# The bias of a feed-forward layer as a nine-row product, and GELU read straight from PSUM

## The chip, the core and the metric

The kernel runs on one core of one Trainium2 chip. Its time is the device time of one execution in microseconds, given as the median of several runs. The profile is of one execution. TensorE (PE) multiplies matrices into PSUM, VectorE (DVE), ScalarE (ACT) and GpSimd (POOL) work on elements, and SyncE (SP) issues most of the transfers. Each engine takes its instructions in order.

## The reference

The input x has 8 sequences of 512 tokens of width 512. Four blocks are added to it one after the other. The change touches the last, a feed-forward block with ternary weights and 8-bit tokens:

```python
def bitlinear(x, W, b):
    w_scale = jnp.clip(jnp.mean(jnp.abs(W)), EPS, None)
    Wq = jnp.clip(jnp.round(W / w_scale), -1.0, 1.0) * w_scale
    x_scale = jnp.clip(jnp.max(jnp.abs(x), axis=-1, keepdims=True), EPS, None)
    xq = jnp.clip(jnp.round(x * (QB / x_scale)), -QB - 1.0, QB) * (x_scale / QB)
    return jnp.einsum('bnd,hd->bnh', xq, Wq) + b
h = bitlinear(layernorm(x), W1, b1)        # width 512 to 2048
h = jax.nn.gelu(h, approximate=False)
x = x + bitlinear(h, W2, b2)               # width 2048 to 512
```

Ahead of it in the same phase stands a gated attention (mLSTM) over eight heads of 64, and the rest of the expert block, whose results are scattered back to the tokens.

## The kernel before

The program has three phases: attention, experts, and the tail. Only the tail changes. It handles one sequence (four tiles of 128 tokens) at a time, in a software pipeline: while the attention part of sequence m runs, the feed-forward part of m - 1 and m - 2 runs too. For each engine an order is written out by hand: `PE_ORDER`, `DVE_ORDER`, `ACT_ORDER`, `POOL_ORDER`, `SP_ORDER`, each with a first part, a period used for sequences 1 to 6, and a rest. An item is (kind, n, offset): n is a tile or a pair of heads, the offset says which sequence relative to the period. The engines meet at semaphores only, so an item that waits holds back everything behind it in its own order.

The kinds that matter here, in the order of the data:

- SC adds the scattered expert results in PSUM (TensorE) and ADD takes them over with statistics (VectorE). LN 0 normalizes (ScalarE), XT transposes, XTC copies, G makes the gates, LOGS their logarithms (Abs, Exp, Ln on ScalarE), ROWS and COLS the decay terms.
- SCO, ST and MIX are the matmuls of a pair of heads. MASK, KS and XG prepare them on GpSimd, DEC is the Exp on ScalarE, PROD and STATE are VectorE's, POUT copies MIX out on ScalarE.
- SQ, NORM, HROOT, SCALE, ADDH, X3, ROOT and LN 1 normalize the heads, add them to x and normalize again.
- TOKENS finds the largest value of each token and its scale `xdeq`. RT rounds, XQ transposes the rounded tokens in bf16 into the PSUM ring `ff` of three banks, CTOK copies them to `xqT`.
- UP of a tile: four banks of 512 hidden values, four products of 128 rows each (L2042). EXPAND on VectorE reads each bank and writes bank x `xdeq` + b1 to `hid` in SBUF (L1859). GELU on ScalarE works on all 2048 in place (L1638). HSCALE takes the largest value of a token (VectorE), RH rounds (ScalarE, L1642), HT transposes (TensorE, two banks), CH copies to `hqT` (ScalarE, L1651; one buffer). DN multiplies down in 16 products (L2058) and FINISH adds to x (VectorE). ADDB adds b2 to x ahead of it (GpSimd), Y stores.

`NX` = 3 places hold x of a sequence from its load to the store of its result, `NH` = 3 places hold `hid` of a tile. ScalarE loads a table of functions when Exp, Ln or GELU is wanted and another set is in.

Of the kernel before, what the change touches and what calls it, by code (L numbers as in the profile page):

```python
# [1110 lines left out]
def tail_phase(nc, sems, A, scratch, out):  # L1111
# [49 lines left out]
    DVE_ORDER = ((("ADD", 0, 0), ("ADD", 1, 0), ("ADD", 2, 0), ("ADD", 3, 0), ("MOM", 0, 0), ("SHIFT", 0, 0),  # L1161
                  ("ROWS", 0, 0), ("COLS", 0, 0), ("STATE", 0, 0), ("PROD", 0, 0), ("ADD", 0, 1),
                  ("ADD", 1, 1), ("ADD", 2, 1), ("STATE", 1, 0), ("PROD", 1, 0), ("STATE", 2, 0),
                  ("ADD", 3, 1), ("MOM", 0, 1)),
                 (("PROD", 2, -1), ("HSCALE", 1, -2), ("PROD", 3, -1), ("STATE", 3, -1), ("EXPAND", 3, -2),
                  ("HSCALE", 2, -2), ("NORM", 0, -1), ("FINISH", 0, -2), ("SHIFT", 0, 0),
                  ("HSCALE", 3, -2), ("SCALE", 0, -1), ("FINISH", 1, -2), ("X3", 0, -1),
                  ("SHIFT", 1, -1), ("ROWS", 0, 0), ("TOKENS", 0, -1), ("COLS", 0, 0),
                  ("FINISH", 2, -2), ("FINISH", 3, -2), ("STATE", 0, 0), ("PROD", 0, 0),
                  ("EXPAND", 0, -1), ("EXPAND", 1, -1), ("ADD", 0, 1), ("ADD", 1, 1),  # L1170
                  ("HSCALE", 0, -1), ("ADD", 2, 1), ("EXPAND", 2, -1), ("STATE", 1, 0),
                  ("PROD", 1, 0), ("STATE", 2, 0), ("ADD", 3, 1), ("MOM", 0, 1)),
                 (("PROD", 2, -2), ("HSCALE", 1, -3), ("PROD", 3, -2), ("STATE", 3, -2), ("EXPAND", 3, -3),
                  ("HSCALE", 2, -3), ("NORM", 0, -2), ("FINISH", 0, -3), ("SHIFT", 0, -1),
                  ("HSCALE", 3, -3), ("SCALE", 0, -2), ("FINISH", 1, -3), ("X3", 0, -2),
                  ("SHIFT", 1, -2), ("ROWS", 0, -1), ("TOKENS", 0, -2), ("COLS", 0, -1),
                  ("FINISH", 2, -3), ("FINISH", 3, -3), ("STATE", 0, -1), ("PROD", 0, -1),
                  ("EXPAND", 0, -2), ("EXPAND", 1, -2), ("HSCALE", 0, -2), ("EXPAND", 2, -2),
                  ("STATE", 1, -1), ("PROD", 1, -1), ("STATE", 2, -1), ("PROD", 2, -1),
                  ("HSCALE", 1, -2), ("PROD", 3, -1), ("STATE", 3, -1), ("EXPAND", 3, -2),  # L1180
                  ("HSCALE", 2, -2), ("NORM", 0, -1), ("FINISH", 0, -2), ("HSCALE", 3, -2),
                  ("SCALE", 0, -1), ("FINISH", 1, -2), ("X3", 0, -1), ("SHIFT", 1, -1),
                  ("TOKENS", 0, -1), ("FINISH", 2, -2), ("FINISH", 3, -2), ("EXPAND", 0, -1),
                  ("EXPAND", 1, -1), ("HSCALE", 0, -1), ("EXPAND", 2, -1), ("HSCALE", 1, -1),
                  ("EXPAND", 3, -1), ("HSCALE", 2, -1), ("FINISH", 0, -1), ("HSCALE", 3, -1),
                  ("FINISH", 1, -1), ("FINISH", 2, -1), ("FINISH", 3, -1)))
    ACT_ORDER = ((("LN", 0, 0), ("LOADW", 0, 0), ("XTC", 0, 0), ("LOGS", 0, 0), ("LATER", 0, 0), ("DEC", 0, 0),
                  ("DEC", 1, 0), ("POUT", 0, 0), ("DEC", 2, 0), ("FLOOR", 0, 0), ("POUT", 1, 0),
                  ("DEC", 3, 0)),
# [9 lines left out]
                  ("CTOK", 0, -2), ("DEC", 0, -1), ("GELU", 0, -2), ("GELU", 1, -2), ("DEC", 1, -1),  # L1199
                  ("RH", 0, -2), ("POUT", 0, -1), ("DEC", 2, -1), ("CH", 0, -2), ("FLOOR", 0, -1),  # L1200
                  ("POUT", 1, -1), ("DEC", 3, -1), ("GELU", 2, -2), ("POUT", 2, -1), ("RH", 1, -2),
                  ("POUT", 3, -1), ("SQ", 0, -1), ("GELU", 3, -2), ("CH", 1, -2), ("RH", 2, -2),
                  ("RH", 3, -2), ("CH", 2, -2), ("LN", 1, -1), ("CH", 3, -2), ("RT", 0, -1),
                  ("CTOK", 0, -1), ("GELU", 0, -1), ("GELU", 1, -1), ("RH", 0, -1), ("CH", 0, -1),
                  ("GELU", 2, -1), ("RH", 1, -1), ("GELU", 3, -1), ("CH", 1, -1), ("RH", 2, -1),
                  ("RH", 3, -1), ("CH", 2, -1), ("CH", 3, -1)))
# [937 lines left out]
```

## Time and profile before

| | |
|---|---|
| median of 3 runs | 2046.35 us (2043.20 to 2050.53) |
| the profiled execution | 2044.19 us |
| its span, first to last instruction | 2042.5 us |
| mean granted TensorE clock | 0.937 of full speed |

A row of the profile names the line of the code, the engine, the tile written and the tiles read, the shape and the count. A granted clock of 1.00 is full speed. The engine waits name who was waited for. The chain is the work that ended last, followed back.

### The profile page before, as it was taken

To read this page: it belongs to the slowest core of one execution; us is meant where nothing else is said; L and a number is where in the kernel's file an instruction comes from. 1 tells how busy PE (TensorE), PEld (TensorE's weight loads), DVE (VectorE), ACT (ScalarE), POOL (GpSimd) and SP (SyncE) were. 2 spreads that over 40 slices of the span, in tenths; PEclk is the share of its full clock that TensorE was granted. 3 is DMA by queue.
4 is the path that set the end of the run, shared out by engine and by line. 5 is a ranking of instruction groups with operands and counts; after the bars stand their busy time and mean duration, and the time that the engine had idled before them with its cause. 6 is when DMAs were issued, how large, how long until landed. Compare 5 with 4: busy or idle time off the path is not lost. (4 is left out here: it accounts for less than half of the span.)

```text
span 2042.5 us, 40039 instructions
## 1 busy us (share of the span) xinstructions
PE 1749.6 (86%) x14608; PEld 1088.2 (53%) x14658; DVE 1334.3 (65%) x2641; ACT 1218.8 (60%) x2361; POOL 604.1 (30%) x1107
## 2 busy tenths in 40 slices
...
GB/s 236 137 130 87 148 103 153 131 97 152 101 131 173 87 167 125 114 135 96 125 71 94 200 162 374 408 296 260 116 118 209 131 117 211 129 117 159 82 26 31
DMA packets 167312, 303.19 MB, mean 148 GB/s; under 512 B 26128, under 2 KB 74320, under 8 KB 158800
## 3 DMA queue, kind: packets, MB, share of 16 engines
...
q14 instruction: 73, 0.60, 0.1%
...
## 5 line engine op out<-in xcount | busy, mean ns | idle before, releaser
L572 DVE TENSOR_REDUCE a_negmax<-a_score 128x1 f32<-128x512 f32 x512 | 347.1, 685 | 114.7 <-PE a_score L711 107.4
L453 ACT ACTIVATE a_prob<-a_score,a_negmax 128x512 f32<-128x512 f32 x512 | 353.7, 693 | 98.4 <-DVE a_negmax L572 98.0
L334 POOL DMA_DIRECT2D a_q_stack<-a_q_parts x512 | 251.2, 499 | 532.2 <-DVE a_q_parts L566 259.8
L711 PE MATMUL a_score<-a_k_stack,a_q_stack 128*128 128x512 f32 x512 | 358.1, 700 | 21.3 <-ACT a_prob L453 12.8
L719 PEld LDWEIGHTS a_turn<-a_ident,a_prob 128*128 128x128 f32 x2048 | 254.6, 141 | 137.3 <-issue 96.2
L719 PE MATMUL a_turn<-a_ident,a_prob 128*128 128x128 f32 x2048 | 309.9, 274 | 3.6 <-ACT a_perm L429 2.0
L342 DVE COPY a_probT<-a_turn 128x512 f32<-128x512 f32 x256 | 176.4, 689 | 201.9 <-PE a_turn L719 201.6
L342 ACT COPY a_probT<-a_turn 128x512 f32<-128x512 f32 x256 | 149.9, 586 | 251.1 <-PE a_turn L719 250.2
L711 PEld LDWEIGHTS a_score<-a_k_stack,a_q_stack 128*128 128x128 f32 x512 | 97.8, 191 | 138.3 <-issue 80.8
L2058 PE MATMUL c_ff<-c_w2T,c_hqT 128*128 128x512 bf16 x485 | 133.3, 431 | 44.3 <-ACT c_hqT L1651 42.1
L793 PE MATMUL a_work<-a_cT,a_Wk 128*128 128x512 f32 x256 | 132.4, 612 | 10.2 <-DMA a_Wk<-in_L_xattn_Wk 10.2
L740 PE MATMUL a_mix<-a_probT,a_v 128*32 128x128 f32 x4096 | 140.1, 278 | 0.1
L2042 PE MATMUL c_ff<-c_w1T,c_xqT 128*128 128x512 bf16 x489 | 114.1, 384 | 26.2 <-DVE c_hid L1859 12.4
L793 PE MATMUL a_work<-a_xT,a_Wq 128*128 128x512 f32 x256 | 134.6, 609 | 0.9 <-ACT a_xT L429 0.9
L793 PE MATMUL a_work<-a_Wo,a_attnT 128*128 128x512 f32 x256 | 131.5, 605 | 0.9 <-DVE a_attnT L590 0.9
L793 PE MATMUL a_work<-a_Wv,a_cT 128*128 128x512 f32 x256 | 131.6, 605 | 0.0
L740 PEld LDWEIGHTS a_mix<-a_probT,a_v 128*32 128x32 f32 x4096 | 105.1, 110 | 22.2 <-issue 21.6
L2058 PEld LDWEIGHTS c_ff<-c_w2T,c_hqT 128*128 128x128 bf16 x512 | 53.0, 108 | 116.1 <-issue 71.8
L453 ACT ACTIVATION_READ_ACCUMULATOR a_prob<-a_score,a_negmax 128x1 f32 x512 | 105.0, 205 | 0.0
L397 POOL TENSOR_TENSOR a_x<-a_x,a_bo 128x512 f32<-128x512 f32 x32 | 40.0, 1280 | 216.0 <-DMA a_x<-in_x 216.0
L1859 DVE SCALAR_TENSOR_TENSOR c_hid<-c_ff,c_xdeq,c_b 128x512 f32<-128x512 f32 x128 | 90.9, 747 | 15.1 <-PE c_ff L2042 9.0
L2042 PEld LDWEIGHTS c_ff<-c_w1T,c_xqT 128*128 128x128 bf16 x512 | 48.2, 99 | 84.6 <-DVE c_hid L1859 18.1
...
## 6 DMA issues: line engine op xcount, KB each, us to landing
a_k_stack<-a_k_parts SPq DMA_DIRECT2D x512, 64.0 KB, 2.7
a_q_stack<-a_q_parts POOLq DMA_DIRECT2D x512, 64.0 KB, 2.4
...
```

The source lines that it names most:

```text
L334: eng.dma_start(stack[kind][i * DH0:(i + 1) * DH0, M % 2, g, :].bitcast(F32), parts[kind][g * DH0:(g + 1) * DH0, part, :].bitcast(F32)).th ...
L342: copy(probT[:, U // HM % 2, U % HM, :, :], turn.bank(entries["P", U])[:, :].rearrange("p (k q) -> p k q", k=T)).then_inc(turn.free[entrie ...
L397: last = nc.gpsimd.tensor_tensor(x1[:, t, :], x1[:, t, :], bo[:, :], ALU.add)
L453: nc.scalar.activation(prob[:, U % 4, :], score.bank(U)[:, :], ACT.Exp, bias=negmax[:, u:u + 1], accum_out=sums[:, head_of(U), tile_of(U): ...
L572: nc.vector.tensor_reduce(negmax[:, U % UNITS:U % UNITS + 1], score.bank(U)[:, :], AX.X, ALU.max, negate=True).then_inc(max_ready, 1)
L711: nc.tensor.matmul(score.bank(U)[:, :], stack["Q"][:, M % 2, g, t * P:(t + 1) * P], stack["K"][:, M % 2, g, :], start=True, stop=True).the ...
L719: last = nc.tensor.transpose(turn.bank(j)[:, k * P:(k + 1) * P], prob[:, U % 4, k * P:(k + 1) * P], ident[:, :])
L740: last = nc.tensor.matmul(mix.bank(M)[g * DH0:(g + 1) * DH0, cols], v[:, b % 2, k, h * DH0:(h + 1) * DH0], probT[:, q % 2, g, k, :], start ...
L793: last = nc.tensor.matmul(work.bank(j)[:, :], lhsT_of(c), rhs_of(c), start=c == 0, stop=c == C - 1)
L1859: nc.vector.scalar_tensor_tensor(hidden(f, t)[:, k * 512:(k + 1) * 512], ff.bank(j)[:, :], xdeq[:, f % 2, t:t + 1], b1[:, k * 512:(k + 1) ...
L2042: last = nc.tensor.matmul(ff.bank(j)[:, :], xqT[:, c, cols(t)], w1T[:, c, k * 512:(k + 1) * 512], start=c == 0, stop=c == C - 1)
L2058: last = nc.tensor.matmul(ff.bank(j)[:, :], hqT[:, k, :], w2T[:, k, :], start=k == 0, stop=k == HC - 1)
```

## The change

1. The first feed-forward bias no longer goes through VectorE. The bank of UP gets a fifth product, of nine rows. Its weights are 1 / `xdeq` of each token, split in three bf16 parts, each three times; its moving operand is b1 split in three bf16 parts, in the nine pairings. So the bank holds the sum plus b1 / `xdeq`.
2. GELU reads the four banks from PSUM with `xdeq` as its scale, and writes `hid`. EXPAND is gone, and `hid_ready` and `gelu_ready` with it.
3. TOKENS also makes 1 / `xdeq` and its parts. XR (TensorE) transposes them, XRC (ScalarE) copies them to `inverse_rows`. The parts of b1 are made once, at the start of the tail, from 256 KB laid out on the host in place of a broadcast load.
4. `NX` is 4: the 8 KB per partition of the old b1 hold a fourth place for x.
5. The orders of TensorE, VectorE, ScalarE and GpSimd are written anew. SyncE's stays.

```diff
-    NX, NH = 3, 3
+    NX, NH = 4, 3
 ...
+                (("HT", 1, -2), ("DN", 0, -2), ("XT", 0, 0), ("G", 0, 0), ("DN", 1, -2), ("HT", 2, -2),
+                 ("HT", 3, -2), ("DN", 2, -2), ("SC", 1, 1), ("ROWS", 0, 0), ("SCO", 0, 0),
+                 ("DN", 3, -2), ("XR", 0, -1), ("XQ", 0, -1), ("ST", 0, 0), ("UP", 0, -1),
+                 ("UP", 1, -1), ("MIX", 0, 0), ("ST", 1, 0), ("SCO", 1, 0), ("SC", 2, 1),
+                 ("SC", 3, 1), ("UP", 2, -1), ("ST", 2, 0), ("SCO", 2, 0), ("MIX", 1, 0),
+                 ("SCO", 3, 0), ("ST", 3, 0), ("MIX", 2, 0), ("HT", 0, -1), ("MIX", 3, 0),
+                 ("SC", 0, 2), ("UP", 3, -1)),
 ...
+                 (("NORM", 0, -1), ("SHIFT", 0, 0), ("HSCALE", 3, -2), ("SCALE", 0, -1), ("FINISH", 0, -2),
+                  ("X3", 0, -1), ("FINISH", 1, -2), ("SHIFT", 1, -1), ("ROWS", 0, 0),
+                  ("TOKENS", 0, -1), ("COLS", 0, 0), ("FINISH", 2, -2), ("FINISH", 3, -2),
+                  ("STATE", 0, 0), ("PROD", 0, 0), ("ADD", 0, 1), ("ADD", 1, 1), ("HSCALE", 0, -1),
+                  ("HSCALE", 1, -1), ("STATE", 1, 0), ("PROD", 1, 0), ("ADD", 2, 1), ("ADD", 3, 1),
+                  ("STATE", 2, 0), ("PROD", 2, 0), ("MOM", 0, 1), ("PROD", 3, 0), ("STATE", 3, 0),
+                  ("HSCALE", 2, -1)),
 ...
+                 (("POUT", 2, -1), ("CH", 0, -2), ("POUT", 3, -1), ("SQ", 0, -1), ("GELU", 3, -2), ("LN", 0, 0),
+                  ("RH", 2, -2), ("XTC", 0, 0), ("CH", 1, -2), ("RH", 3, -2), ("LOGS", 0, 0),
                   ("CH", 2, -2), ("LN", 1, -1), ("LATER", 0, 0), ("CH", 3, -2), ("RT", 0, -1),
+                  ("XRC", 0, -1), ("CTOK", 0, -1), ("DEC", 0, 0), ("GELU", 0, -1), ("GELU", 1, -1),
+                  ("FLOOR", 0, 0), ("POUT", 0, 0), ("DEC", 1, 0), ("RH", 0, -1), ("GELU", 2, -1),
+                  ("DEC", 2, 0), ("POUT", 1, 0), ("DEC", 3, 0), ("RH", 1, -1)),
 ...
+                  (("KS", 0, 0), ("MASK", 0, 0), ("XG", 0, 0), ("ADDB", 0, -1), ("KS", 1, 0), ("KS", 2, 0),
+                   ("MASK", 1, 0), ("XG", 1, 0), ("XG", 2, 0), ("MASK", 2, 0), ("MASK", 3, 0),
+                   ("KS", 3, 0), ("XG", 3, 0), ("ROOT", 0, 1), ("HROOT", 0, 0), ("ADDH", 0, 0),
+                   ("ROOT", 1, 0)),
 ...
-                        sp.dma_start(b1[:, :], A["L1_ffn_b1"].partition_broadcast(P)).then_inc(ff_bias_in, 16)
 ...
+                act.dma_start(b1_full, A["ffn_b1"]).then_inc(b1_in, 16)
 ...
+                def copy_inverse(f):
+                    if f > 0:
+                        wait_full(act, "UP", f - 1, T - 1, UP_JOBS - 1)
+                    j = job["XR", f, 0]
+                    ff.wait_full(act, 0, j)
+                    nc.scalar.copy(inverse_rows[:, :], ff.bank(j)[:, :].bitcast(BF16)[:, 0:S]).then_inc(ff.free[j % 3], 1)
 ...
                 def gelu(f, t):
-                    act.wait_ge(hid_ready, f * T + t + 1)
-                    nc.scalar.activation(hidden(f, t), hidden(f, t), ACT.Gelu).then_inc(gelu_ready, 1)
+                    act.wait_ge(xdeq_ready, f + 1)
+                    q = f * T + t - NH
+                    if q >= 0:
+                        act.sem_inc(act_parted, 1)
+                        wait_full(act, "HT", q // T, q % T, HT_JOBS - 1)
+                    for k in range(UP_JOBS):
+                        j = job["UP", f, t] + k
+                        ff.wait_full(act, 0, j)
+                        nc.scalar.activation(hidden(f, t)[:, k * 512:(k + 1) * 512], ff.bank(j)[:, :], ACT.Gelu,
+                                             scale=xdeq[:, f % 2, t:t + 1]).then_inc(ff.free[j % 3], 1)
 ...
+                dve.wait_ge(const, 2)
+                for k in range(3):
+                    step(nc.vector.tensor_reduce(thirds[:, k:k + 1], ident[:, :].rearrange("p (q r) -> p q r", r=FG)[:, :, k:9:3], AX.XY, ALU.add))
+                dve.wait_ge(b1_in, 16)
+                step(nc.vector.tensor_copy(b1_rows[:, :], b1_full))
 ...
+                nc.vector.scalar_tensor_tensor(b1_rows[:, :], b1_rest, thirds[:, 2:3], b1_sum, ALU.mult, ALU.add).then_inc(b1_ready, 1)
 ...
+                    dve.sem_inc(xdeq_ready, 1)
+                    if m > 0:
+                        wait_full(dve, "XR", m - 1, 0)
+                    spread = lambda k: inverse[:, k, :].unsqueeze(2).unsqueeze(3).to_broadcast([P, T, UP_JOBS, 3])
+                    step(nc.vector.reciprocal(inverse[:, 0, :], xdeq[:, m % 2, :]))
+                    for k in range(2):
+                        step(nc.vector.tensor_copy(inverse_cols[:, :, :, 3 * k:3 * k + 3], spread(k)))
+                        step(nc.vector.tensor_tensor(inverse[:, k + 1, :], inverse[:, k, :], inverse_cols[:, :, 0, 3 * k], ALU.subtract))
+                    nc.vector.tensor_copy(inverse_cols[:, :, :, 6:9], spread(2)).then_inc(inverse_ready, 1)
 ...
+                def turn_inverse(f):
+                    pe.wait_ge(inverse_ready, f + 1)
+                    j = job["XR", f, 0]
+                    ff.wait_free(pe, 0, j)
+                    for t in range(T):
+                        last = nc.tensor.transpose(ff.bank(j)[:, :].bitcast(BF16)[:, cols(t)], inverse_cols[:, t, :, :].rearrange("p k r -> p (k r)"), identb[:, :])
+                    last.then_inc(ff.full[j % 3], 1)
 ...
                         for c in range(C):
-                            last = nc.tensor.matmul(ff.bank(j)[:, :], xqT[:, c, cols(t)], w1T[:, c, k * 512:(k + 1) * 512],
-                                                    start=c == 0, stop=c == C - 1)
+                            nc.tensor.matmul(ff.bank(j)[:, :], xqT[:, c, cols(t)], w1T[:, c, k * 512:(k + 1) * 512],
+                                             start=c == 0, stop=False)
+                        rows = slice(k * FG, k * FG + 9)
+                        last = nc.tensor.matmul(ff.bank(j)[:, :], inverse_rows[rows, cols(t)], b1_rows[rows, :], start=False, stop=True)
                         last.then_inc(ff.full[j % 3], 1)
```

## Rows read from the trace of the kernel before

**Rows 1.** The page: busy us, share of the span and instructions of each engine

```profile
PE 1749.6 (86%) x14608; PEld 1088.2 (53%) x14658; DVE 1334.3 (65%) x2641; ACT 1218.8 (60%) x2361; POOL 604.1 (30%) x1107
```

**Rows 2.** The chain that ended last, from 1400 us: start, us, what

```profile
1464.48 8.28 PE c_ff L2042 x31
...
1770.53 1.11 ACT c_xqT L1633
...
1927.76 4.69 PE c_ff L2042 x21
```

**Rows 3.** Timeline of the last stretch: start, us, instructions, idle before

```profile
1996.78 9.66 PE L2042 MATMUL c_ff<-c_w1T,c_xqT 128*128 128x512 bf16 x43 [1.87 <-ACT c_xqT L1633]
```

**Rows 4.** The chain, last stretch

```profile
2034.57 3.63 PE c_ff L2058 x16
```

**Rows 5.** Timeline of ScalarE in one interval: start, us, instructions, idle before

```profile
1693.30 2.12 ACT L1633 ACTIVATE c_xqT<-c_ff,c_unoff 128x1024 bf16<-128x1024 int16 x2 [1.45 <-PE c_ff L1927]
...
1724.34 1.28 ACT L1638 ACT_TABLE_LOAD   x1
1725.63 1.91 ACT L1638 ACTIVATE c_hid<-c_hid 128x2048 f32<-128x2048 f32 x1
...
1732.91 0.66 ACT L1559 COPY c_hraw<-c_mix 128x260 f32<-128x260 f32 x2 [2.84 <-PE c_mix L2020]
```

**Rows 6.** Windows: length, then PE, PEld, DVE, ACT, POOL busy, clock, DMA

```profile
1695.42:1733.57 38.15, 35.91 (x307) 23.33 (x311) 33.87 (x59) 22.85 (x27) 22.39 (x35) 1.00 0.69 230
1733.57:1771.64 38.07, 27.75 (x307) 16.99 (x309) 26.49 (x69) 32.39 (x40) 15.73 (x34) 0.96 0.24 76
```

**Rows 7.** Waits of TensorE, 1643.1 to 1719.8: total us, times, longest

```profile
PE c_ff L2058 <- ACT c_hqT L1651: 4.3, 3, 2.8
PE c_ff L1927 <- ACT c_hqT L1651: 3.4, 1, 3.4
PE c_ff L2042 <- DVE c_hid L1859: 1.6, 1, 1.6
```

**Rows 8.** Instructions by shape, 1643.1 to 1719.8: busy us, mean ns, idle before

```profile
L1859 DVE SCALAR_TENSOR_TENSOR c_hid<-c_ff,c_xdeq,c_b 128x512 f32<-128x512 f32 x16 | 11.3, 746 | 1.2 <-PE c_ff L2042 0.4 <-DVE c_state L1795 0.3 <-DVE c_stats L1703 0.2
...
L1642 ACT ACTIVATE c_hid<-c_hid,c_rndo,c_hr 128x2048 f32<-128x2048 f32 x4 | 8.4, 2095 | 0.6 <-DVE c_hr L1872 0.4 <-ACT c_xT L1601 0.2
...
L1514 POOL TENSOR_TENSOR c_x<-c_x,c_b 128x512 f32<-128x512 f32 x4 | 5.0, 1272 | 0.2 <-POOL c_rstd L1466 0.2
...
L1601 ACT COPY c_xT<-c_work 128x512 f32<-128x512 f32 x4 | 2.1, 602 | 1.1 <-PE c_work L1927 1.1
...
L1846 DVE TENSOR_SCALAR c_xdeq<-c_xscale,c_wscale 128x4 f32<-128x4 f32 x1 | 0.2, 223 | 0.0
```

**Rows 9.** The chain in one interval, 1700 to 1745: start, us, what

```profile
1713.05 1.73 PE c_mix L2014 x16
1714.78 0.82 PE c_mix L2020 x12
1715.59 0.50 PE c_work L2003 x12
...
1716.11 1.06 PE c_mix L1943 x8
...
1717.84 0.91 PE c_ff L1927 x16
1718.75 1.09 PE c_work L1992 x16
...
1726.93 3.40 PE c_ff L2042 x15
```

**Rows 10.** Timeline of VectorE at the start of the tail

```profile
1351.80 0.69 DVE L1723 TENSOR_TENSOR c_x<-c_x,c_mix 128x512 f32<-128x512 f32 x1 [4.34 <-PE c_mix L1946]
```

**Rows 11.** Windows, as Rows 6

```profile
1683.00:1686.70 3.70, 3.70 (x12) 1.41 (x11) 3.13 (x6) 3.00 (x4) 0.00 (x0) 0.62 0.02 4
```

**Rows 12.** Waits of ScalarE, 1695.42 to 1733.57

```profile
ACT c_hraw L1559 <- PE c_mix L2020: 8.9, 3, 4.1
```

More of the change, by code:

```diff
@@ L1134, in tail_phase @@
     XQ_JOBS, HT_JOBS, UP_JOBS = T * C // PACK, HC // PACK, HID // 512
-    NX, NH = 3, 3
+    NX, NH = 4, 3
     PE_ORDER = ((("SC", 0, 0), ("SC", 1, 0), ("SC", 2, 0), ("SC", 3, 0), ("SC", 0, 1), ("XT", 0, 0), ("G", 0, 0),
-                 ("ROWS", 0, 0), ("SCO", 0, 0), ("ST", 0, 0), ("SC", 1, 1), ("SC", 2, 1),
-                 ("ST", 1, 0), ("SCO", 1, 0), ("MIX", 0, 0), ("ST", 2, 0), ("SC", 3, 1),
+                 ("SC", 1, 1), ("ROWS", 0, 0), ("SCO", 0, 0), ("ST", 0, 0), ("MIX", 0, 0),
+                 ("ST", 1, 0), ("SCO", 1, 0), ("SC", 2, 1), ("SC", 3, 1), ("ST", 2, 0),
@@ L1161, in tail_phase @@
     DVE_ORDER = ((("ADD", 0, 0), ("ADD", 1, 0), ("ADD", 2, 0), ("ADD", 3, 0), ("MOM", 0, 0), ("SHIFT", 0, 0),
                   ("ROWS", 0, 0), ("COLS", 0, 0), ("STATE", 0, 0), ("PROD", 0, 0), ("ADD", 0, 1),
[L1163 to L1178, printed above, removed]
-                  ("STATE", 1, -1), ("PROD", 1, -1), ("STATE", 2, -1), ("PROD", 2, -1),
[L1180 to L1186, printed above, removed]
@@ new lines, in tail_phase @@
+                 (("NORM", 0, -2), ("SHIFT", 0, -1), ("HSCALE", 3, -3), ("SCALE", 0, -2), ("FINISH", 0, -3),
+                  ("X3", 0, -2), ("FINISH", 1, -3), ("SHIFT", 1, -2), ("ROWS", 0, -1),
+                  ("TOKENS", 0, -2), ("COLS", 0, -1), ("FINISH", 2, -3), ("FINISH", 3, -3),
+                  ("STATE", 0, -1), ("PROD", 0, -1), ("HSCALE", 0, -2), ("HSCALE", 1, -2),
+                  ("STATE", 1, -1), ("PROD", 1, -1), ("STATE", 2, -1), ("PROD", 2, -1),
+                  ("PROD", 3, -1), ("STATE", 3, -1), ("HSCALE", 2, -2), ("NORM", 0, -1),
+                  ("HSCALE", 3, -2), ("SCALE", 0, -1), ("FINISH", 0, -2), ("X3", 0, -1),
+                  ("FINISH", 1, -2), ("SHIFT", 1, -1), ("TOKENS", 0, -1), ("FINISH", 2, -2),
+                  ("FINISH", 3, -2), ("HSCALE", 0, -1), ("HSCALE", 1, -1), ("HSCALE", 2, -1),
+                  ("HSCALE", 3, -1), ("FINISH", 0, -1), ("FINISH", 1, -1), ("FINISH", 2, -1),
+                  ("FINISH", 3, -1)))
@@ L1187, in tail_phase @@
     ACT_ORDER = ((("LN", 0, 0), ("LOADW", 0, 0), ("XTC", 0, 0), ("LOGS", 0, 0), ("LATER", 0, 0), ("DEC", 0, 0),
-                  ("DEC", 1, 0), ("POUT", 0, 0), ("DEC", 2, 0), ("FLOOR", 0, 0), ("POUT", 1, 0),
+                  ("FLOOR", 0, 0), ("POUT", 0, 0), ("DEC", 1, 0), ("DEC", 2, 0), ("POUT", 1, 0),
                   ("DEC", 3, 0)),
[2 rows of a table removed]
[2 rows of a table added]
                   ("CH", 2, -2), ("LN", 1, -1), ("LATER", 0, 0), ("CH", 3, -2), ("RT", 0, -1),
-                  ("CTOK", 0, -1), ("DEC", 0, 0), ("GELU", 0, -1), ("GELU", 1, -1), ("DEC", 1, 0),
-                  ("RH", 0, -1), ("POUT", 0, 0), ("DEC", 2, 0), ("CH", 0, -1), ("FLOOR", 0, 0),
-                  ("POUT", 1, 0), ("DEC", 3, 0), ("GELU", 2, -1)),
[3 rows of a table removed]
[L1199 to L1206, printed above, removed]
@@ new lines, in tail_phase @@
+                  ("FLOOR", 0, 0), ("POUT", 0, 0), ("DEC", 1, 0), ("RH", 0, -1), ("GELU", 2, -1),
+                  ("DEC", 2, 0), ("POUT", 1, 0), ("DEC", 3, 0), ("RH", 1, -1)),
[3 rows of a table added]
+                  ("XRC", 0, -2), ("CTOK", 0, -2), ("DEC", 0, -1), ("GELU", 0, -2), ("GELU", 1, -2),
+                  ("FLOOR", 0, -1), ("POUT", 0, -1), ("DEC", 1, -1), ("RH", 0, -2), ("GELU", 2, -2),
+                  ("DEC", 2, -1), ("POUT", 1, -1), ("DEC", 3, -1), ("RH", 1, -2), ("POUT", 2, -1),
+                  ("CH", 0, -2), ("POUT", 3, -1), ("SQ", 0, -1), ("GELU", 3, -2), ("RH", 2, -2),
+                  ("CH", 1, -2), ("RH", 3, -2), ("CH", 2, -2), ("LN", 1, -1), ("CH", 3, -2),
+                  ("RT", 0, -1), ("XRC", 0, -1), ("CTOK", 0, -1), ("GELU", 0, -1), ("GELU", 1, -1),
+                  ("RH", 0, -1), ("GELU", 2, -1), ("RH", 1, -1), ("CH", 0, -1), ("GELU", 3, -1),
+                  ("RH", 2, -1), ("CH", 1, -1), ("RH", 3, -1), ("CH", 2, -1), ("CH", 3, -1)))
@@ L1295, in tail_phase @@
         gate_kernels = hid[:, NH - 1, D:D + 2 * C * 2 * FG]
+        b1_full, b1_rest, b1_sum = (hid[:, NH - 2, k * 512:(k + 1) * 512] for k in range(3))
         hscale, hr, hdeq = sb("hscale", [P, T]), sb("hr", [P, T]), sb("hdeq", [P, T])
```

82 lines of the change are left out of this document (42 added, 40 removed), and 30 rows, old and new, of tables (ACT_ORDER, PE_ORDER).

## The prediction

> **What bounds the kernel now.** I read the page first, then the chain of waits, then windows, engine waits and shapes of one interval. The page gives PE 86% of the span, but over all phases [rows 1]; the change touches only the last phase, so its own rows count.
>
> The chain there repeats: the first product of UP for tile 0 of a sequence stands at 1464.48, and of the sixth sequence after it at 1927.76 [rows 2]. That is 463.3 us for six intervals, 77.2 each. The last UP begins at 1996.78 [rows 3], 69.0 later, and the last DN ends at 2038.20 [rows 4].
>
> I cut one interval at two points on ScalarE: the end of CTOK at 1695.42 and the end of the last POUT at 1733.57 [rows 5]; the next CTOK ends at 1771.64 [rows 2]. Stretch A (1695.42 to 1733.57) is 38.15 us long with PE busy 35.91, ACT 22.85, DVE 33.87. Stretch B is 38.07 long with PE 27.75, DVE 26.49, but ACT 32.39 [rows 6]. So A belongs to TensorE, with VectorE close behind, and B to ScalarE, with 38.07 - 32.39 = 5.7 us of waits. TensorE's waits in an interval are mostly for c_hqT (4.3 and 3.4, stretch B) and for c_hid (1.6, stretch A) [rows 7]. In the latter UP of tile 2 lacks a bank, since VectorE does HSCALE 0 ahead of EXPAND 2.
>
> **The change, part by part.**
>
> *EXPAND removed.* Sixteen of them at 746 ns [rows 8] are 12 us of VectorE per interval. They stand in its queue between a full bank and GELU; only the 1.6 us wait is on TensorE's path. VectorE gets six small operations in TOKENS (0.22 us each by the one on xdeq [rows 8], so 1.4), ahead of COLS. COLS waits for ROWS on TensorE, and freed time covers it: nothing.
>
> *GELU from PSUM.* Before, one of 2048 elements from SBUF, 1.91 us [rows 5]. Now four of 512 with a per-partition scale. No row is that. The nearest is a copy of 512 from PSUM, 602 ns [rows 8]. A rounding of 2048 with scale and bias takes 2095 ns [rows 8], 0.187 more than GELU without them, so one operand is about 0.09, and I take 0.602 + 0.09 = 0.69. Ends 0.60 (the scale free) and 0.79 (as both operands). A tile: 2.76 in place of 1.91, +0.85.
>
> *Tables.* In the new order GELU comes after Exp four times in place of three (GELU 0, then FLOOR and DEC in Exp, GELU 2, DEC 2 and 3 in Exp, GELU 3): eight loads an interval, six before. One more falls in A, one in B, 1.28 us each; a load at 1724.34 has its GELU start at 1725.63, right behind it [rows 5]. The Trainium skill, "ScalarE: Activation LUTs", What ACT_TABLE_LOAD costs, speaks against the change: it adds a drain of about 1380 ns to each load of 1283 ns. An estimate by that page: two more switches would cost 5.3 us per interval in place of 2.6. It is a rival below.
>
> *Nine-row products.* Sixteen of 512 columns per interval. Sixteen full products take 3.40 us in the chain, 0.2125 each [rows 9]; I take the same, since columns are the same: UP of a tile goes from 3.40 to 4.25. Ends: nothing (if nine rows overlapped a neighbour), and 0.43 (half clock). Three UPs lie in A: +2.55, from 0 to +5.1. The fourth lies in B, hidden behind SQ and GELU 3 of ScalarE.
>
> *XR and XRC.* Four transposes, 0.25 us, and a copy of 512, 0.60 [rows 8], ahead of CTOK: +0.60 on ScalarE in B.
>
> *New orders.* On TensorE SC 1 leaves A for B (between DN 2 and ROWS), UP 3 leaves A for the end, and DN 0 goes behind HT 1; DN 1 now follows XT and G, so the copy CH 1 runs under G. MIX 0 stands right behind UP 1. On GpSimd ADDB, four adds of 1272 ns [rows 8], 5.1 us, moves ahead of KS 1 and MASK 1. MASK 1 has to be ready for DEC 1, which now stands behind POUT 0: two UPs and a MIX after CTOK, some 12 us. ADDB takes 5.1 of these; the 6.9 left have to do for XG, two KS and MASK itself, which I take as just enough: hidden. If that cover is gone, DEC 1 and with it MIX 1 are late by what is lacking, at most the 5.1. SyncE's order stays. X no longer waits for the store of Y 3, so the M and GBC loads behind it are issued some 2 us earlier; they end no wait on TensorE's path today.
>
> *The sum, stretch A, by TensorE.* Three UPs 12.75; four MIX at 1.73 + 0.82 = 2.55 to 2.75, 10.6; three ST at 0.50; three SCO at 1.09; two SC at 1.73 (1716.11 to 1717.84); HT 0.91 [rows 9]: 12.75 + 10.6 + 1.5 + 3.3 + 3.5 + 0.9 = 32.5. With 0.7 for the last POUT [rows 5], 33.2. The same count for the old A (four UPs of 3.4, three SC) gives 35.8, so 2.4 of waits, of which 1.6 was c_hid. I keep 0.8: **34.0**. ScalarE in A: 22.85 - 3 x 1.91 + 3 x 2.76 + 1.28 = 26.7, and if the UPs hold it for their 12.75 instead of 8.3, 31.2; still under 34.
>
> *Stretch B, by ScalarE.* 32.39 + 0.85 (GELU 3) + 1.28 (load) + 0.60 (XRC) = 35.1. Waits: two go (copies under G), two come (DN 2 before CH 3, DN 3 before XR). I keep 5.4: **40.5**.
>
> Together 74.5 against 77.2, -2.7; six times, -16.2.
>
> *Once each.* The seventh interval (no SC, ruled by NORM, roots, LN 1): -0.5. The start: XR and XRC ahead of the first UP, +0.8; the eleven operations that split the bias fit the 4.34 us in which VectorE waits [rows 10], and where they don't, ADD 2 waits longer for its transfer. The drain, from the first UP to the last DN, was 2038.20 - 1996.78 = 41.4. Now by ScalarE's queue: two UPs 8.5 and the last GELU part 9.3; RH 0 11.4; GELU 2 14.2; RH 1 16.3; CH 0 18.5; GELU 3 21.3; RH 2 23.4; CH 1 after DN 0 (25.1) 27.3; DN 1 30.7; CH 2 33.4; DN 2 36.9; CH 3 39.1; DN 3 42.6. That is +1.2, and 0.8 for products at half clock: +2.0. EXPAND's removal does not pay there, as ScalarE does the evacuation in series.
>
> Sum: -16.2 - 0.5 + 0.8 + 2.0 = -13.9. The profiled execution took 2044.19; 2030.3. The median shown is 2.2 above it: **2032**.
>
> **The clock.** DN 2 ran with 0.62 granted at 1683 to 1686.7 [rows 11], behind a gap of 3.4 us [rows 7]; that is a mean between the two levels of 1.2 and 2.4 GHz; full speed would be 3.40 us for its products [rows 9]. My new gap there is 2.3. I count the loss as before; at full clock it would give 1 us per interval back.
>
> **The rivals.**
>
> *ScalarE becomes the bound in A too (slower).* Place: GELU 0 to 2, each held in an in-order queue by its UP, with DEC 1, POUT 1 and DEC 2 queued behind it, and MIX behind those. Today ScalarE waits 8.9 us in A for MIX before POUT [rows 12]. If these stay, A is 31.2 + 8.9 = 40.1; with B 80.6, +3.4, six times +20: with the one-time terms 2069. It decides from 77.2 - 40.5 - 31.2 = 5.5 us of such waits. For: UP and GELU now go in lockstep. Against: MIX 0 stands where POUT 0 wants it, and three banks let GELU lag. Chance 0.17.
>
> *The gain of A is spent in B (no change).* B has the new load, XRC, the longer GELU and UP 3 in front of HT 1; if its waits grow by 2.5 us (CH 3 behind DN 2 and SC 1 in the way), B is 43 and the interval 77: 2047. Chance 0.15.
>
> *Half the waits vanish and products of nine rows cost little (much faster).* A 31.5, B 39.8: 71.3, six times -5.9 and the once-terms: 2013. Chance 0.10.
>
> *Each switch of table drains ScalarE.* If the drain lay outside the 1283 ns, A or B would get 1.38 more per new load, 2.8 per interval, which is the gain: about 2049. The old window shows no such gap behind a load. (By the drain of the skill's page named above.) Chance 0.03.
>
> *The forecast.* Chance 0.55.
>
> **The numbers.** GELU at 0.60 or 0.79 moves B by 0.4 to either side, some 2.5 us in all. The nine-row bounds move A by -2.55 or +2.55: 18 us to each side, 2014 and 2050. The range of 2015 to 2054 leaves out the worse half of the ScalarE rival and the far end of the much faster one. A measurement here tells about 0.3% from no change, 6 us: 2040 to 2052. Faster: nearly all of the forecast's 0.55 and the 0.10, 0.64. Same: 0.15, the table case and a bit of the forecast, 0.19. Slower 0.17.
>
> **What would show it.** In the profile after: the first UPs of sequences 74 to 75 us apart; 16 more matmuls of 512 columns per interval at about 0.21 us each; GELU forms of 512 elements near 690 ns; eight table loads; the wait for c_hqT ahead of DN 1 gone and that ahead of DN 2 left; no wait for c_hid. I would be wrong if ScalarE is busy over 35 us of a shorter A, if a GELU of 512 takes over 0.8 us, if a load is followed by a gap, or if the drain grows by over 4 us.

## The result, and the profile after

The kernel after took 2039.19 us (median of 8 runs, 2036.79 to 2041.76), the kernel before 2046.44 us on the same chip (8 runs, 2041.12 to 2050.53). The ratio is 0.9965, with a 95% interval of 0.9951 to 0.9979: 0.35% faster, 7 us. The forecast was 2032, twice that gain.

The page of the profile after, busy time by engine as in [rows 1]: TensorE is busy 45 us longer than before, VectorE 78 us less, ScalarE 43 us longer.

```profile
PE 1795.0 (88%) x14768; PEld 1091.9 (54%) x14818; DVE 1256.1 (62%) x2571; ACT 1262.1 (62%) x2479; POOL 604.0 (30%) x1108
```

The chain of after (start, duration, what), the second piece of CTOK in each interval; it answers to [rows 2]. The starts are shown; each piece ends about 0.25 us ahead of the first UP of its sequence.

```profile
1464.46 1.11 ACT c_xqT L1637
...
1543.76 1.12 ACT c_xqT L1637
...
1617.63 1.12 ACT c_xqT L1637
...
1691.51 1.12 ACT c_xqT L1637
...
1765.38 1.12 ACT c_xqT L1637
...
1839.25 1.12 ACT c_xqT L1637
...
1914.24 1.12 ACT c_xqT L1637
...
1985.10 1.12 ACT c_xqT L1637
```

The first interval is 79.3 us long, those between 1543.76 and 1839.25 are 73.87 each, the sixth is 75.0, the seventh 70.9. The first six are 449.8 us against 463.3 before. The same four middle intervals of before lie between these two lines of its chain:

```profile
1541.22 1.11 ACT c_xqT L1633
...
1848.23 1.11 ACT c_xqT L1633
```

That is 76.75 each, and the first one there was longer too (78.5). So the middle of the tail became 2.9 us faster per interval, close to the forecast's 2.7, and much of the gain was lost at the two ends.

The same two stretches as [rows 6], cut at the same events (end of CTOK, end of the last POUT, end of the next CTOK), and the last stretch before UP and its first 10.7 us; windows of after, columns as there.

```profile
1692.63:1728.76 36.13, 35.19 (x294) 21.29 (x300) 23.10 (x48) 26.38 (x37) 24.17 (x36) 1.00 0.72 241
1728.76:1766.50 37.74, 34.01 (x342) 19.28 (x339) 27.69 (x72) 34.52 (x44) 14.62 (x32) 1.00 0.26 78
...
1453.50:1466.00 12.50, 6.23 (x51) 5.12 (x53) 7.61 (x26) 9.45 (x13) 3.98 (x5) 0.50 0.41 114
1466.00:1476.70 10.70, 10.50 (x23) 2.41 (x22) 4.57 (x8) 4.75 (x7) 10.40 (x12) 0.50 1.03 336
```

Stretch A is 36.13 (38.15 before) and TensorE is busy in 35.19 of it. Stretch B is 37.74 (38.07) with ScalarE busy 34.52 and TensorE now 34.01. In the last row TensorE is busy for 10.50 of 10.70 us at a granted clock of 0.50, the level of 1.2 GHz: half the speed costs 10.7 / 2 = 5.4 us, which is the 5.4 by which the first interval exceeds 73.9. The clock was at that level before UP began, in a stretch in which TensorE was busy half the time. The kernel before lost less there, 20 x 0.07 = 1.4 us of its first 20 us of UP:

```profile
1464.48:1484.48 20.00, 18.11 (x108) 8.64 (x109) 16.90 (x26) 10.69 (x9) 10.27 (x13) 0.93 0.77 263
```

TensorE's waits in this interval, as [rows 7].

```profile
PE c_ff L1952 <- ACT c_hqT L1670: 1.0, 1, 1.0
...
PE c_ff L2078 <- ACT c_hid L1656: 0.4, 1, 0.4
PE c_ff L2096 <- ACT c_hqT L1670: 0.4, 1, 0.4
```

The waits for c_hqT went from 4.3 + 3.4 to 1.0 + 0.4, that for a bank from 1.6 to 0.4.

Shapes of the same interval, as [rows 8]: GELU from PSUM, and GELU's table loads.

```profile
L1656 ACT ACTIVATE c_hid<-c_ff,c_xdeq 128x512 f32<-128x512 f32 x16 | 10.5, 685 | 3.9 <-PE c_ff L2081 3.9
...
L1656 ACT ACT_TABLE_LOAD x3 | 3.8, 1283 | 2.8 <-PE c_ff L2081 2.8
```

The nine-row product is what [rows 8] could not show. The timeline of after, TensorE's matmuls and then its weight loads in three banks of UP:

```profile
1696.41 0.38 PE L2081 MATMUL c_ff<-c_b_rows,c_inverse_rows 9*128 9x512 bf16 x1
1696.73 1.04 PE L2078 MATMUL c_ff<-c_w1T,c_xqT 128*128 128x512 bf16 x4
1697.70 0.38 PE L2081 MATMUL c_ff<-c_b_rows,c_inverse_rows 9*128 9x512 bf16 x1
1698.01 1.04 PE L2078 MATMUL c_ff<-c_w1T,c_xqT 128*128 128x512 bf16 x4
...
1696.41 0.09 PEld L2081 LDWEIGHTS c_ff<-c_b_rows,c_inverse_rows 9*128 9x128 bf16 x1 [0.42 <-issue]
1696.72 0.55 PEld L2078 LDWEIGHTS c_ff<-c_w1T,c_xqT 128*128 128x128 bf16 x4 [0.23 <-issue]
```

Matmul durations overlap their successors, so starts are what counts: 1696.73 to 1698.01 is 1.285 us per bank. A bank of four full products is 0.85 by the forecast's count ([rows 9]: 3.40, taken for 16 products, though the row has 15). The fifth product therefore takes 0.435, though the granted clock is 1.00. Run 1 below has five full products in 1.08, so four in 0.86, and by that the nine-row product takes 0.42. Its weight load begins at 1696.41, the moment its matmul begins, and so does the load of the next full product: neither was done ahead.

The drain, TensorE in the timeline of after; it answers to [rows 3, 4].

```profile
2005.73 1.04 PE L2078 MATMUL c_ff<-c_w1T,c_xqT 128*128 128x512 bf16 x4 [1.58 <-ACT c_hqT L1670]
...
2010.71 3.40 PE L2096 MATMUL c_ff<-c_w2T,c_hqT 128*128 128x512 bf16 x15
2016.36 5.30 PE L2096 MATMUL c_ff<-c_w2T,c_hqT 128*128 128x512 bf16 x16 [2.25 <-ACT c_hqT L1670]
...
2030.30 5.17 PE L2096 MATMUL c_ff<-c_w2T,c_hqT 128*128 128x512 bf16 x16 [2.25 <-ACT c_hqT L1670]
```

From the first UP (1986.47, 0.25 behind the end of CTOK, as the trace lacks the record of that product) to the end of the last DN (2035.47) it is 49.0 us; before it was 41.4. UP of tile 3 lacks a bank for 1.58 us: HT 0 holds it until CH 0 has read it, and CH 0 stands behind RH 1 on ScalarE. Two of the four DN take 5.2 to 5.3 us in place of 3.6: half clock.

### The profile page after: what moved, and what is told of

Same layout as the page of the kernel before. It is cut to its first block and busy times, and to the rows that moved or that the text cites. A ratio compares the mean times of both kernels' runs of the same rounds, so it can differ in the third digit from the quotient of the medians.

```text
span 2040.0 us, 40464 instructions
## 1 busy us (share of the span) xinstructions
PE 1795.0 (88%) x14768; PEld 1091.9 (54%) x14818; DVE 1256.1 (62%) x2571; ACT 1262.1 (62%) x2479; POOL 604.0 (30%) x1108
## 5 line engine op out<-in xcount | busy, mean ns | idle before, releaser
L2078 PE MATMUL c_ff<-c_w1T,c_xqT 128*128 128x512 bf16 x489 | 131.9, 391 | 22.2 <-ACT c_xqT L1637 10.5
L793 PE MATMUL a_work<-a_cT,a_Wk 128*128 128x512 f32 x256 | 133.6, 617 | 10.7 <-DMA a_Wk<-in_L_xattn_Wk 10.7
L2096 PE MATMUL c_ff<-c_w2T,c_hqT 128*128 128x512 bf16 x485 | 120.4, 397 | 15.2 <-ACT c_hqT L1670 12.9
L1656 ACT ACTIVATE c_hid<-c_ff,c_xdeq 128x512 f32<-128x512 f32 x128 | 84.2, 686 | 39.4 <-PE c_ff L2081 39.1
L1896 DVE TENSOR_REDUCE c_hscale<-c_hid 128x1 f32<-128x2048 f32 x32 | 73.1, 2286 | 54.7 <-ACT c_hid L1656 51.6
```

Source lines behind the costliest of these rows:

```text
L793: last = nc.tensor.matmul(work.bank(j)[:, :], lhsT_of(c), rhs_of(c), start=c == 0, stop=c == C - 1)
L1656: nc.scalar.activation(hidden(f, t)[:, k * 512:(k + 1) * 512], ff.bank(j)[:, :], ACT.Gelu, scale=xdeq[:, f % 2, t:t + 1]).then_inc(ff.free ...
L1896: step(nc.vector.tensor_reduce(hscale[:, s], hidden(f, t), AX.X, ALU.max, apply_absolute_value=True))
L2078: nc.tensor.matmul(ff.bank(j)[:, :], xqT[:, c, cols(t)], w1T[:, c, k * 512:(k + 1) * 512], start=c == 0, stop=False)
L2096: last = nc.tensor.matmul(ff.bank(j)[:, :], hqT[:, k, :], w2T[:, k, :], start=k == 0, stop=k == HC - 1)
```

## The experiments

Ratios are to the kernel before, run on the same chip beside the changed one.

**1. The bias product over all 128 rows.** Is it the short row range that costs, or a fifth product as such?

```diff
+        b1_apart = sb("b1_apart", [P, 4, 512], BF16)
+                step(nc.vector.memset(b1_apart[:, :, :], 0.0))
+                for k in range(4):
+                    last = nc.vector.tensor_copy(b1_apart[k * FG:(k + 1) * FG, k, :], b1_rows[k * FG:(k + 1) * FG, :])
-                        rows = slice(k * FG, k * FG + 9)
-                        last = nc.tensor.matmul(ff.bank(j)[:, :], inverse_rows[rows, cols(t)], b1_rows[rows, :], start=False, stop=True)
+                        last = nc.tensor.matmul(ff.bank(j)[:, :], inverse_rows[:, cols(t)], b1_apart[:, k, :], start=False, stop=True)
```

> The changed kernel with the bias product made over all 128 rows: the stationary operand is the whole of inverse_rows (zero outside nine rows of each group of 32), the moving one a copy of the bias parts that is zero outside the group of bank k. Same result. In the changed kernel a bank of UP takes 1.285 us, 0.435 over its four full products. Theory A (a change of the rows in use between two products costs about 0.11 us at each edge): a bank falls to 1.06 us, the twelve banks of stretch A give back 2.7 us per interval, and the time falls by some 16 to 22 us, to about 2020. Rival B (a fifth product with operands from other tiles costs 0.435 whatever its rows): bank stays at 1.28, time stays at 2039 within 3.

Measured: 2018.9 us, ratio 0.986 (0.9834 to 0.9886). Its timeline, matmuls and weight loads:

```profile
1683.08 0.38 PE L2085 MATMUL c_ff<-c_b_apart,c_inverse_rows 128*128 128x512 bf16 x1
1683.30 1.03 PE L2083 MATMUL c_ff<-c_w1T,c_xqT 128*128 128x512 bf16 x4
...
1684.38 1.03 PE L2083 MATMUL c_ff<-c_w1T,c_xqT 128*128 128x512 bf16 x4
...
1682.87 0.10 PEld L2085 LDWEIGHTS c_ff<-c_b_apart,c_inverse_rows 128*128 128x128 bf16 x1
```

The bank takes 1.08 us in place of 1.285, with 119 more rows in the product. The load begins at 1682.87, 0.21 ahead of its matmul. So the cost is that of a change of the row range, 0.2 us per bank for two changes. The loads that start only with their products fit this, about 0.1 us each; that they are the whole of it is read from their starts and not tested apart. The Trainium skill, "TensorE: Matmul & The Clock Gate", Step-by-step: what each phase is for, says that the engine pulls a weight load ahead of matmuls in flight when the row groups don't conflict or the load goes to the background buffer, and that a load's time goes by its columns, not its rows. The second agrees (0.09 us for 9 rows, 0.10 for 128); the first is seen for full rows after full rows, and is not seen here where the row range changes.

One interval of this kernel, in its chain, is 72.07 us against 73.87:

```profile
1605.41 1.13 ACT c_xqT L1638
...
1677.48 1.12 ACT c_xqT L1638
```

That gives 1.8 us for this interval, and 2.0 on average over the second to the sixth (1533.85 to 1894.39, 360.5 us, against 370.5). Stretch A of the interval behind it, cut as above, is 33.92 us in place of 36.13:

```profile
1678.60:1712.52 33.92, 33.09 (x294) 22.13 (x300) 22.42 (x48) 26.22 (x37) 24.14 (x36) 1.00 0.81 257
```

The profiled execution as a whole is 24.1 us shorter than that of after, and not all of this is the price of the row range. The tail began 4.1 us earlier (CTOK at 1460.38, after 1464.46), before any bias product had run. The first interval is 73.5 us in place of 79.3, with 0.90 granted in the first 20 us of UP where after had 0.72. The drain is 44.6 in place of 49.0, and 1.7 of that is one DN that ran at full clock (3.61 in place of 5.30). What made the tail start earlier and the clock rise earlier I have not explained.

**2. The nine-row product twice.** The second one is of the same rows as the first, so only one pair of changes is left for two products. The kernel adds the first bias twice and so does not compute the reference.

```diff
+                        for again in range(2):
-                        last = nc.tensor.matmul(..., start=False, stop=True)
+                            last = nc.tensor.matmul(..., start=False, stop=again == 1)
```

> The changed kernel with the nine-row product of each bank issued twice in a row (so the bias counts double). Theory A (cost at the edges, 0.11 each, and 0.2125 for the columns): a bank goes from 1.285 to 1.50 us, and the time rises by 0.21 x 12 x 7 = 18 us, to about 2057. Rival C (a nine-row product is slow by itself, 0.435): a bank goes to 1.72 us, and the time rises by 36 us, to about 2075.

Measured: 2077.52 us, ratio 1.015 (1.0098 to 1.0201). The timeline, and the window of the first UPs:

```profile
1717.56 1.04 PE L2078 MATMUL c_ff<-c_w1T,c_xqT 128*128 128x512 bf16 x4
1718.53 0.60 PE L2082 MATMUL c_ff<-c_b_rows,c_inverse_rows 9*128 9x512 bf16 x2
1719.06 1.04 PE L2078 MATMUL c_ff<-c_w1T,c_xqT 128*128 128x512 bf16 x4
```

```profile
1467.00:1500.00 33.00, 31.92 (x122) 12.55 (x120) 12.67 (x24) 14.04 (x19) 16.93 (x19) 0.51 0.43 149
```

The bank takes 1.50 us, 0.215 more than 1.285: the second product costs its columns and nothing else. Together with run 1 this settles it: some 0.215 for the columns, plus 0.2 for going to nine rows and back. The whole time alone would have spoken for the rival, which was given 2075. It rose by more than the columns because of the clock: in the profiled execution TensorE ran its first 33 us of UP at 0.51 (first interval 91.2 us, a later one 76.8), and the UP of the drain again at 0.52 for 35.7 us (drain 63 us). The four executions spread from 2068 to 2089.

**3. The bias product left out.** It gives the ceiling: what the rest of the change is worth. The kernel leaves out the first bias and so does not compute the reference.

```diff
-                            nc.tensor.matmul(..., start=c == 0, stop=False)
-                        last = nc.tensor.matmul(ff.bank(j)[:, :], inverse_rows[rows, cols(t)], b1_rows[rows, :], start=False, stop=True)
+                            last = nc.tensor.matmul(..., start=c == 0, stop=c == C - 1)
```

> The changed kernel with the nine-row product left out (so the first bias is not added); XR and XRC stay. If TensorE rules stretch A throughout, twelve banks give back 0.435 each, 5.2 us per interval, and the interval is 68.7 instead of 73.9: about 2000. Rival (ScalarE is close behind: GELU of three tiles, four loads, POUT): it takes over in stretch A, the interval stays above 71, and the time above 2016.

Measured: 2006.63 us, ratio 0.9799 (0.977 to 0.9829). The product as it stands thus costs some 34 us (0.9965 - 0.9799 = 0.0166 of 2046), of which run 1 gives back 21 (0.0105); both are whole times, with the two ends in them. The interval is 70.7 on average, not shorter, as TensorE then waits; its waits from 1600 to 1671:

```profile
PE c_ff L2078 <- ACT c_hid L1656: 2.7, 3, 1.6
PE c_mix L1968 <- DMA c_res<-scratch_res: 1.6, 1, 1.6
```

So ScalarE's GELU is the next bound, with 2.7 us of waits for a bank where after has 0.4. The wait for the transfer of c_res stands in two of the four middle intervals only.

**4. Three places in place of four.**

```diff
-    NX, NH = 4, 3
+    NX, NH = 3, 3
```

> The changed kernel with NX = 3, so that the load of x waits again for the store of the sequence three before it. My theory: the store has landed some 2 us after FINISH 3 and nothing on TensorE's path waits for what stands behind the load on SyncE; 2039 within 4. Rival: the load lands about 2 us later, ADD 0 and ADD 1 with it, MIX 0 finds its banks taken, and each interval is 1 to 2 us longer: 2046 to 2052.

Measured: 2036.46 us, ratio 0.9951 (0.9933 to 0.9968), against 0.9965 with four. The fourth place is worth nothing that these runs can tell.

**5. The new orders with the old work.** EXPAND, GELU in place, three places, as before; all items in the new orders, EXPAND 0 and 1 ahead of ADD 0, EXPAND 2 ahead of STATE 2, EXPAND 3 behind NORM.

```diff
-                 (("HT", 1, -2), ("DN", 1, -2), ("XT", 0, 0), ("G", 0, 0), ("HT", 2, -2), ("HT", 3, -2),
+                 (("HT", 1, -2), ("DN", 0, -2), ("XT", 0, 0), ("G", 0, 0), ("DN", 1, -2), ("HT", 2, -2),
...
+                  ("STATE", 0, 0), ("PROD", 0, 0), ("EXPAND", 0, -1), ("EXPAND", 1, -1), ("ADD", 0, 1), ("ADD", 1, 1),
```

> The kernel before (EXPAND on VectorE, GELU in SBUF, three places) in the new orders of the engines, without XR and XRC; EXPAND 0 and 1 ahead of ADD 0, EXPAND 2 ahead of STATE 2, EXPAND 3 behind NORM. My theory: what the change gained came from the orders, not from the work moved: stretch B loses its waits for c_hqT and runs at full clock (37.7 less the 2.7 us of table load, XRC and longer GELU), stretch A is 36.1 less three fifth products (5.2) plus some waits on VectorE: intervals of 68 to 71, the time 2005 to 2025. Rival: the new orders need GELU out of PSUM, since EXPAND behind HSCALE or NORM holds the banks of ff; then UP waits for VectorE by 3 us and more in each interval, and the time is at or over 2039.

Measured: 2112.07 us, ratio 1.0291 (1.0253 to 1.0329). I had expected a gain; this theory fell. TensorE's waits in one interval of 87 us, and windows of it:

```profile
PE c_ff L2017 <- DVE c_hid L1834: 3.3, 3, 2.1
...
PE c_work L1967 <- DVE c_decay L1754: 1.5, 1, 1.5
```

```profile
1671.00:1689.00 18.00, 17.34 (x110) 14.57 (x110) 8.22 (x27) 8.00 (x13) 2.37 (x12) 0.50 0.26 83
```

VectorE, with 12 us of EXPAND left, is late with the banks of UP and with the decay terms, and TensorE then works 18 us at half clock, which alone is 8.7 us.

**6. The drain reordered.** The last items only: CH 0 ahead of RH 1 on ScalarE, DN 0 ahead of HT 1 on TensorE.

```diff
-                  ("RH", 0, -1), ("GELU", 2, -1), ("RH", 1, -1), ("CH", 0, -1), ("GELU", 3, -1),
+                  ("RH", 0, -1), ("GELU", 2, -1), ("CH", 0, -1), ("RH", 1, -1), ("GELU", 3, -1),
-                 ("HT", 0, -1), ("UP", 3, -1), ("HT", 1, -1), ("DN", 0, -1), ("DN", 1, -1),
+                 ("HT", 0, -1), ("UP", 3, -1), ("DN", 0, -1), ("HT", 1, -1), ("DN", 1, -1),
```

> The changed kernel with two items moved in the last part only: CH 0 ahead of RH 1 on ScalarE, and DN 0 ahead of HT 1 on TensorE, for the last sequence. In the profile UP 3 waits 1.58 us for CH 0 and DN 1 waits 2.25 us for CH 1 and then runs at half clock (5.3 us instead of 3.6). Theory: the drain, 49.2 us, falls by 1.6 to 3: about 2036.5. Rival: ScalarE is the drain's chain, the same work in another order, nothing beyond 1 us: 2039.

Measured: 2035.9 us, ratio 0.9936 (0.9917 to 0.9955). The interval touches that of after (0.9951 to 0.9979), so the whole time hardly tells the two apart. The drain in its timeline:

```profile
2008.44 3.63 PE L2096 MATMUL c_ff<-c_w2T,c_hqT 128*128 128x512 bf16 x16
2014.83 3.61 PE L2096 MATMUL c_ff<-c_w2T,c_hqT 128*128 128x512 bf16 x16 [1.87 <-ACT c_hqT L1670]
...
2027.08 3.61 PE L2096 MATMUL c_ff<-c_w2T,c_hqT 128*128 128x512 bf16 x16 [2.25 <-ACT c_hqT L1670]
```

First UP to last DN is 44.4 us in place of 49.0. DN 1 starts 1.3 us earlier in it (28.6 against 29.9 after the first UP), and none of the four runs at half clock, which is 3.3 us. The last one follows the same wait of 2.25 us as in after, where it took 5.17, so the wait alone doesn't decide the clock.

**7. Runs 1 and 6 together.** Both edits above.

> The 128-row product of e1 and the two moves of e6 together. If they add: 2018.9 less 1.6 to 3, about 2016.5.

Measured: 2017.03 us, ratio 0.9848 (0.9825 to 0.9871), against 0.986 for run 1 alone: not told apart. Its drain is 45.4 us, and that of run 1 in the order of after 44.6, so here the new order shortened nothing. Its last DN took 5.32 us, half clock again, as did that of run 1. These two are the fastest kernels here that compute the whole reference, 1.4 to 1.5% faster than before.

**8. Rows 0 to 31 of each group in place of 9.** One execution. Does any short row range pay?

```diff
-                        rows = slice(k * FG, k * FG + 9)
+                        rows = slice(k * FG, (k + 1) * FG)
```

> The changed kernel with 32 rows in the bias product in place of nine (the rest are zero, same result). If the edge cost is owed to any row range short of 128, a bank stays at 1.285 us; if it is owed to a number of rows that is not 32, 64 or 128, it falls to 1.06.

Measured: 2040.19 us. Its timeline:

```profile
1697.63 1.04 PE L2078 MATMUL c_ff<-c_w1T,c_xqT 128*128 128x512 bf16 x4
1698.60 0.38 PE L2081 MATMUL c_ff<-c_b_rows,c_inverse_rows 32*128 32x512 bf16 x1
1698.92 1.04 PE L2078 MATMUL c_ff<-c_w1T,c_xqT 128*128 128x512 bf16 x4
```

The bank is 1.285 as with nine. A full group of 32 pays as nine rows do.

**9. The new work in the old orders.** The counterpart of run 5; of the old orders only GELU 2 and GELU 3 are moved, which would lock otherwise. The lines show the move of GELU 2 against the kernel before.

```diff
-                  ("RH", 0, -1), ("POUT", 0, 0), ("DEC", 2, 0), ("CH", 0, -1), ("FLOOR", 0, 0),
-                  ("POUT", 1, 0), ("DEC", 3, 0), ("GELU", 2, -1)),
+                  ("RH", 0, -1), ("GELU", 2, -1), ("POUT", 0, 0), ("DEC", 2, 0), ("CH", 0, -1), ("FLOOR", 0, 0),
+                  ("POUT", 1, 0), ("DEC", 3, 0)),
```

> The computation of after (nine-row products, GELU straight from PSUM, XR and XRC, four places) in the orders of before, with XR ahead of XQ, XRC ahead of CTOK, EXPAND gone, and only the moves without which the queues would lock: GELU 2 behind RH 0, GELU 3 behind POUT 2. So GELU 2 stands ahead of POUT 0 and DEC 2 on ScalarE, UP 3 again ahead of MIX 3 and HT 1, and ADDB behind XG on GpSimd. Theory (the new work needs its new orders: ScalarE must not hold POUT 0 behind GELU 2, and GELU 2 is released only when the third UP has ended, 15 us after CTOK): MIX 1 to 3 come late by the time of DEC 2 behind GELU 2 and POUT 0, TensorE gets waits of 2 to 5 us more per interval, the interval is 76 to 79 us and the time 2055 to 2085. Rival (the saving comes from the work alone, orders matter little): interval near 74, time 2035 to 2045.

Measured: 2094.98 us, ratio 1.0254 (1.0227 to 1.0282), above the range that I gave. One interval in its chain is 82.3 us:

```profile
1627.43 1.13 ACT c_xqT L1573
...
1709.70 1.12 ACT c_xqT L1573
```

ScalarE in its timeline: GELU 0 to 2 each fill bank by bank, and RH 0 ahead of GELU 2 waits for HSCALE.

```profile
1637.99 0.69 ACT L1592 ACTIVATE c_hid<-c_ff,c_xdeq 128x512 f32<-128x512 f32 x1 [0.60 <-PE c_ff L2017]
...
1645.49 2.10 ACT L1597 ACTIVATE c_hid<-c_hid,c_rndo,c_hr 128x2048 f32<-128x2048 f32 x1 [3.07 <-DVE c_hr L1835]
```

TensorE's waits for c_hqT are back too, 3.4 and 1.6 us in the stretch from 1600 to 1680. How the 8.4 us over after's interval divide among these I did not split.

Runs 5 and 9 with before and after make a square: old work and new orders 1.029, new work and old orders 1.025, both new 0.9965. Neither half gains by itself.

## Why the prediction was right and wrong

The direction was right and the time lies in its range, but the size was off by a factor of two. The terms of the sum, against the two profiled executions (2044.19 and 2041.76):

| term | forecast | measured |
|---|---|---|
| up to the first UP | +0.8 | +1.3 |
| six intervals | -16.2 | -13.5 |
| the seventh | -0.5 | +1.9 |
| the drain | +2.0 | +7.6 |
| behind the last DN | 0 | +0.3 |
| sum | -13.9 | -2.4 |

Each column is one execution. The medians differ by 7 us and these two by 2.4, as that of after is the longest of its eight, 2.6 above its median, and that of before is 2.2 below its own.

**The nine-row product is the step that failed.** It was taken at 0.2125 "since columns are the same", and costs 0.42 to 0.435 (run 8 too). The range's upper end had the same figure, 0.43, but for half clock; the granted clock was 1.00. Columns cost what the forecast said (run 2: 0.215 for one more); what was missing is the change of the row range, behind which the trace shows two weight loads that start only with their products. In A that is 12 x 0.22 = 2.7 us, and A came out at 36.13 in place of 34.0, 2.1 too long. Run 1 takes the change of rows out, and its A is 33.92: the rest of the count of A held.

**The sum over the intervals** failed in two more places. The two stretches of before are 38.15 + 38.07 = 76.2 us, but their new value, 74.5, was set against 77.2, the mean of all six intervals. Like with like gives -1.7 per interval and -10.3 for six, and with the other terms 2038 us. The 1.0 by which the mean lay above this interval was counted as gained, without a reason; in after the mean (75.0) still lies 1.1 above the interval that was cut (73.9). And that interval came so near to 74.5 by luck, as A was 2.1 too short and B 2.8 too long in the forecast. The product alone does not account for the time either: with it at about its forecast price, run 1 gained some 29 us (its ends included), twice the forecast.

**The drain** was forecast at 43.4 and took 49.0. Up to DN 0 it lost 2.5 us (24.2 against 21.7 after the first UP). That is the product, for two UPs take 10.3 in place of 8.5, and in run 1 DN 0 starts 21.6 after the first UP (1987.53), though UP 3 waits 1.73 us for its bank there too. The other 3.1 lie behind DN 0: two DN at half clock cost 3.2, for which the forecast had 0.8, and 0.7 are not split. The forecast had named a drain more than 4 us longer as a sign that it was wrong, and it became 7.6 longer. In run 6 the new order brings DN 1 forward by 1.3, and without half clock the drain is 44.4; run 7 against run 1 shows no such gain, so what the order is worth stays open. So does what sets the clock there: the same DN behind the same 2.25 us wait ran at both levels.

**The seventh interval** was 70.9 in place of 68.5. In run 1, with the product over all rows, it is 70.2, so 0.7 of the 2.4 go to the product. In run 7, with the same product, it is 69.1 (CTOK at 1892.62 and 1961.69), and there no DN takes over 4.2 us, where after and run 1 have two at half clock (5.2 to 5.3 us for the 16 products). Before had two as well (5.83 and 6.09 us).

**The first interval** has 5.4 us of half clock, and before had 1.4. Without either, the six intervals would have given -17.5, a little more than forecast. Over the kernels with one short product per bank, the length of that interval follows the clock granted from 1466 to 1476: 79.3 at 0.50 (after and run 6), 77.2 at 0.66 (run 8), 76.1 at 0.82 (run 4). I did not find what sets it.

**Stretch B** came out better: 37.74 against 40.5. ScalarE's work was right, 34.5 busy against 35.1. The waits were not: I kept 5.4, and 3.2 remained. I had left a gap of 2.3 us ahead of DN 2; TensorE waits 0.4 there. The half clock of [rows 11] is gone with it, the clock of B is 1.00 (0.96 before). That is the 1 us that the forecast named and did not count.

**What held.** GELU of 512 from PSUM 0.685 us (0.69). Eight table loads per interval, six before. Three of them are GELU's, and two were before, where the forecast had four and three. ADDB hidden: no wait for MASK or DEC in the list. The fourth place worth nothing (run 4). The bias split hidden in part: its last operation ends at 1354.62 where ADD began at 1351.80 before. The wait for a bank fell from 1.6 to 0.4, where I had written that none would be left.

**The rivals.** *ScalarE bound in A* did not come: 26.38 busy, and TensorE is the longer by 8.8. Run 3 shows how near it is: take the product away and ScalarE holds TensorE for 2.7 us in the interval shown. *The gain of A spent in B* did not come either; B fell by 0.3. *Nine rows cost little* is refuted by the bank of 1.285. *The table drain*: a load starts at the end of the function before it and is followed at once by its own, in the timeline of after:

```profile
1715.98 0.69 ACT L1656 ACTIVATE c_hid<-c_ff,c_xdeq 128x512 f32<-128x512 f32 x1 [0.60 <-PE c_ff L2081]
1716.68 1.28 ACT L1555 ACT_TABLE_LOAD   x1
1717.97 1.15 ACT L1555 ACTIVATE c_decay<-c_negm 128x512 f32<-128x512 f32 x2
```

The 1283 ns of the Trainium skill, "ScalarE: Activation LUTs", What ACT_TABLE_LOAD costs, agree with the trace (1283 mean); the drain of 1380 ns that it adds shows neither ahead of the load nor behind it.

**Open.** Work and order could not be split (runs 5 and 9 lose both), so the reasons for the shorter B are read from the waits and not shown one by one. What grants half clock at the start and in the drain is open. So is why the tail of run 1 began 4.1 us earlier.
